# GroupNorm with attention on one core: the first maxima tile is issued ahead of the unit's values in even steps

**Profiler page.** One profiled execution on the slowest core, in us unless ns is written; L12 is line 12 of the kernel. 1 busy time (PEld: TensorE's weight loads), 2 busy tenths in 40 slices (PEclk: granted clock), 3 DMA queues, 4 the chain that ended last, 5 costly groups with the idle time before them and its releaser, 6 DMA issues.

```text
span 3402.1 us, 101092 instructions
## 1 busy us (share of the span) xinstructions
PE 3281.0 (96%) x40728; PEld 2034.6 (60%) x40728; DVE 2277.1 (67%) x4066; ACT 2751.1 (81%) x4094; POOL 2543.7 (75%) x2235
## 2 busy tenths in 40 slices
PE   2899999999999999999999999999999999999998
PEld 1455666666666666666665666666666665666665
DVE  7666766767667676766767767676766767666664
ACT  4688888888888888888888888788888888788786
POOL 5477777777777777777777777777777777777776
PEclk6999999999999999999999999999999999999999
DMA  3477887888888797887888888788788888777786
GB/s 105 92 148 135 159 158 152 158 157 159 146 163 158 146 168 147 158 156 154 162 150 163 148 161 161 146 165 151 154 161 152 161 152 162 148 146 148 136 152 130
DMA packets 1343506, 512.66 MB, mean 151 GB/s; under 512 B 1242432, under 2 KB 1291584, under 8 KB 1343040
## 3 DMA queue, kind: packets, MB, share of 16 engines
q1 hardware_dynamic: 1343040, 506.19, 78.6%
HBM read 69.74 MB, written 33.55 MB: 30 GB/s over the span
## 4 chain that ended last, share of the span: by engine, by line
PE 83%; DVE 6%; POOL 4%; ACT 2%; issue 2%; DMA 2%; SPq 1%; DVEq 0%; ACTq 0%; POOLq 0%
PE G L494 15%; PE F L573 12%; PE G L622 9%; PE G L524 8%; PE M L536 7%; PE O L579 6%; PE O L581 6%; PE O L580 6%; PE S L553 6%; PE S L554 6%; DVE mx L1062 2%; POOL flo L1412 2%; POOL plo L1405 2%; DMA qk<-mxs 1%; ACT fhi L869 1%
## 5 line engine op out<-in xcount | busy, mean ns | idle before, releaser
L1412 POOL TENSOR_TENSOR flo<-f,fhi 128x512 f16<-128x512 f32 x1024 | 1172.2, 1166 | 442.3 <-ACT f L871 412.9
L1405 POOL TENSOR_TENSOR plo<-p,phi 128x512 f16<-128x512 f32 x1024 | 1198.6, 1171 | 373.0 <-ACT p L860 370.4
L1052 DVE TENSOR_REDUCE fmx<-F 128x1 f32<-128x1024 f32 x512 | 626.8, 1224 | 559.5 <-PE F L573 559.5
L1062 DVE TENSOR_REDUCE mx<-M 128x1 f32<-128x512 f32 x1016 | 700.0, 689 | 434.3 <-PE M L536 433.0
L860 ACT ACTIVATE phi<-S 128x512 f16<-128x512 f32 x1024 | 623.7, 609 | 445.8 <-PE S L554 445.6
L494 PE MATMUL G<-xh,wT 128*128 128x512 f16 x3072 | 759.2, 380 | 6.5 <-DVE xh L1026 6.5
L860 ACT ACTIVATE p<-S 128x512 f32<-128x512 f32 x1024 | 625.4, 611 | 0.0
L869 ACT ACTIVATE fhi<-F,fbias 128x1024 f16<-128x1024 f32 x512 | 573.1, 1119 | 6.4 <-DVE fbias L1054 5.5
L871 ACT ACTIVATE f<-F,fbias 128x1024 f32<-128x1024 f32 x512 | 577.6, 1128 | 0.0
L573 PE MATMUL F<-qk 128*128 128x512 f16 x2048 | 526.0, 379 | 2.2 <-ACT f L871 2.2
L579 PE MATMUL O<-vb,phi 128*128 128x65 f16 x4096 | 476.9, 194 | 4.0 <-POOL plo L1405 3.0
(11 more groups left out here) (133 smaller groups left out, 5418.3 us busy)
## 6 DMA issues: line engine op xcount, KB each, us to landing
xin<-in_x_dram SPq DMA_DIRECT2D x64, 512.0 KB, 4.2
qk<-qkhi SPq DMA_DIRECT2D x256, 128.0 KB, 3.3
qk<-qkhi SPq DMA_DIRECT2D x512, 64.0 KB, 2.1
yb<-in_x_dram SPq DMA_DIRECT2D x60, 512.0 KB, 3.9
out_dram<-yb SPq DMA_DIRECT2D x60, 512.0 KB, 3.2
qk<-qklo SPq DMA_DIRECT2D x128, 128.0 KB, 3.2
qk<-qklo SPq DMA_DIRECT2D x256, 64.0 KB, 2.4
fhiT<-fhi SPq DMA_TRANSPOSE x512, 3.3
```

The costliest lines, as they stand in the source:

```text
L1052: nc.vector.tensor_reduce(fmx[:, n % 2:n % 2 + 1], F[:, :], AX.X, ALU.max, negate=True).then_inc(f_max, 1)
L1062: nc.vector.reduce_max(mx2[:, t, half:half + 1], bank[:, :], AX.X).then_inc(reduced, 1)
L1405: nc.gpsimd.tensor_tensor(plo[:, s % 2, :], p32[:, s % 2, :], phi[:, s % 2, :], ALU.subtract).then_inc(plo_done, 1)
L1412: lo = nc.gpsimd.tensor_tensor(flo[:, n % 2, cols], f32[:, cols], fhi[:, n % 2, cols], ALU.subtract)
```

**Starting point.**

| what | value |
|---|---|
| time, median of 3 runs | 3403.39 us (3402.55 to 3405.98) |
| the profiled execution: time, span | 3403.86 us, 3402.1 us |
| busy: TensorE, ScalarE, GpSimd, VectorE | 96%, 81%, 75%, 67% |
| chain of waits: TensorE, VectorE, GpSimd, ScalarE | 83%, 6%, 4%, 2% |
| mean granted TensorE clock | 0.991 |
| TensorE idle before L536, released by VectorE L1062 | 21.5 us |
| the same in the window from 110 to 340 us, which holds most of the first image | 17.5 us, 22 times |

**Task.**

```python
# x: (16, 512, 32, 32) f32, 8 heads of 64 channels, 32 groups, N = 1024 positions
x_norm = group_norm32(x, gamma, beta)
qkv = jnp.einsum('oc,bchw->bohw', w_qkv, x_norm) + b_qkv[None, :, None, None]
q, k, v = jnp.split(qkv, 3, axis=1)          # each reshaped to (b, H, d, n)
attn = jnp.einsum('bhdn,bhdm->bhnm', q, k) * d ** (-0.5)
attn = jax.nn.softmax(attn, axis=-1)
out = jnp.einsum('bhnm,bhdm->bhdn', attn, v).reshape(b, c, h, w)
return x + jnp.einsum('oc,bchw->bohw', w_proj, out) + b_proj[None, :, None, None]
```

**Change tried.** In the steps that have both, the first maxima tile is issued before the unit's values instead of after them. These are steps 8, 10, 12 and 14. Steps 0, 2, 4 and 6, which have no maxima tile, keep their order. No instruction is added or removed.

```diff
                 if in_steps(s):
                     scores(s)
-                if t % 2 == 0 and in_units(n - TURNED):
+                late_unit = t % 2 == 0 and in_units(n - TURNED)
+                if late_unit and t not in MAX_TILES:
                     unit_values(n - TURNED)
                 if has_next:
                     next_values(g, t, V_LEAD.get(t, ()))
...
                     max_tile(g + 1, i, M)
+                if late_unit and t in MAX_TILES:
+                    unit_values(n - TURNED)
                 if t < QK_NEXT and has_next:
                     for group, part in QK_PARTS.get(t, ()):
                         queries_keys(g + 1, group, part)
```

**Forecast.** TensorE, busy 96% of the span, was taken to bound the kernel. Waiting saved, 0.23 x 60 = 14 us plus 2.5 us in the first image, about 16 to 17 us together, gave 3387 us, range 3378 to 3400.

**Outcome.** Change in run time: -0.36%.

The kernel took 3391.61 us (median of 7 runs, 3388.25 to 3393.65), against 3404.2 us for the kernel before on the same chip (median of 7, 3400.53 to 3405.98). The ratio is 0.9964, with a 95% interval of 0.9952 to 0.9975: 12.6 us, or 0.36%, faster. The profiled execution took 3388.97 us, 14.9 us less than the profiled one of before.

What follows compares the result with a forecast made beforehand.

Steps and rivals of the forecast that it cites:

- TensorE sets the end, and no work is added or removed: Whole kernel: TensorE is busy 96% of the span and carries 83% of the wait chain; only its waiting time can be gained.
- Steps 12 and 14 gain 0.09 us each per pair: Second maxima tile of steps 12 and 14 no longer waits for the first's reduction: about 0.09 us each, over 60 pairs.
- Step 10 gains nothing: Step 10 of a head pair: 18 projection matmuls between the tiles already hide the reduction, so no gain.
- Step 8 gains perhaps 0.05 us: Step 8 of a head pair: perhaps 0.05 us gained, since VectorE reaches its reduction without idling.
- The first image gains 2.5 us: First image, steps 8 and 12, no output projection between the tiles: second tile 0.3 us sooner, 8 times, 2.5 us.
- The early tile may have to wait for the reduction of the step before: Step 8 margin only 0.2 us; 0.5 us lost in each of 64 pairs gives about 3418 us; slower by over 0.2%: 0.07.

**Why the prediction held, and where its sum was off.**

The main cause is the one that was forecast. Every pair of heads goes through 16 steps; each step from 7 to 14 computes two tiles of scores from which VectorE takes the row maxima. The two share one bank, and the second could not start before VectorE had reduced the first. In steps with only four projection matmuls between the tiles, the second started 1.17 us after the first where the matmul spacing allows 1.08. With the first tile ahead of the 24 matmuls of the unit's values, the reduction runs under them, and steps 8, 12 and 14 fell from 2.91 to 2.82 us. In the traces that is 16.8 us in images 2 to 16, with 3.9 us from the first image; 5.3 us were given back in other steps, which leaves the 15.4 us by which the traces differ. That it is the reduction and not the place of the matmul was shown by reducing only half of the columns: in the old order the three steps fell to 2.82 us as well, and with this short reduction the new order made them only 0.5 us shorter together, instead of 16.8. The Trainium skill says in "Perfetto Trace Analysis", section "Matmuls", that independent matmul groups should rotate through different banks so that the evacuation of one overlaps the matmuls of the next; here all eight banks are in use, and the change gets the overlap by order instead.

Point by point:

- TensorE sets the end, and no work is added or removed: it held. TensorE is busy 96% in both, and only waiting went.
- Steps 12 and 14 gain 0.09 us each per pair, 10.8 us in all: measured 5.3 and 5.9 us, 11.2 us.
- Step 10 gains nothing: it held from the second image on, 2.95 us in all the kernels; reordering it alone gave a ratio of 1.0 (0.9991 to 1.001). In the first image its new order made step 11 shorter by 1.5 us, which the prediction did not see.
- Step 8 gains perhaps 0.05 us, since VectorE reaches its reduction without idling: this term was mis-sized. Step 8 gained 0.09 us like the others, 5.6 us instead of 3. Whether VectorE idled ahead of the reduction doesn't matter: before, the second tile started 0.06 us after the reduction's end in step 8 as in steps 12 and 14. The distance between the tiles grew from 1.17 to 1.81 us with the 24 matmuls in it, and from the second image on the reduction ended 0.39 us ahead of the second tile in the median, never less than 0.12 us.
- The first image gains 2.5 us, 0.3 us in each of its steps 8 and 12: measured 3.9 us, but not where it was put. Step 12 gained 1.7 us. Step 8 gained 0.8 us, in two of the four pairs, and step 9 lost the same there. Step 11 gained 1.5 us and step 14 gained 1.0 us (0.7 of it in one pair), which the sum did not have. That this term came out near its size was in part luck.
- The early tile may have to wait for the reduction of the step before, 3418 us: this did not come about. In the very pair that the prediction took its margin from, the weight load of the early tile did wait for that reduction, but only 0.16 us and under a running matmul: the scores matmul started at 1714.69 and the tile at 1714.91, one spacing later.
- Giving back was not in the sum at all, and this is the step that failed: the local gains came to 20.7 us, more than the 16 to 17 forecast, and the net gain to 15.4 in the traces and 12.6 in the medians. The traces lost 1.5 us in step 9 and 1.2 us in step 2 of the second pairs. In step 9 the cause is shown: VectorE, fed sooner in step 8, starts its subtraction of two operands in SBUF while GpSimd's still has 0.60 us to run, and takes 1.14 instead of 0.71 us; with step 8 left in the old order it took 0.71 us and step 9 its old 3.91. The Trainium skill, "SBUF — State Buffer", section "SBUF: two separate sides", calls the port pair that VectorE and GpSimd share an exclusive lock: of a VectorE operation with two SBUF inputs and a GpSimd one that reads SBUF, the first to start keeps it for its whole instruction and the other blocks. The traces agree, but for a constant: the subtraction took 0.43 us longer, not 0.60, and in all six traces the loss is what GpSimd had left less 0.13 to 0.14 us. In step 2 of the second pairs the values matmuls wait for GpSimd's subtraction, 0.17 us where it was 0.08. This came with steps 12 and 14, and not with step 10 alone; that GpSimd is the later one there, so that what TensorE gains ahead of it is lost again, is argued, and which link of GpSimd's chain holds it was not tried.
- The first pairs' step 7, where TensorE sometimes waits ahead of its first tile, in part for the DMA of the keys, was 2.4 us longer in the trace after. With steps 12 and 14 alone reordered it was 0.4 us shorter, with step 10 alone 1.7 us shorter. It scatters between executions, and no part of the result is put down to it. So of the 5.3 us given back in the traces, 2.7 have a place that comes with the change, and 2.4 are this scatter.

The predicted 3387 us lies 4.6 us below the measured 3391.61, inside the range of 3378 to 3400.

**What to carry to other kernels.**

When two tiles share one bank and cannot have two, put independent work that TensorE has anyway between them, and price it by the distance from the first matmul to the second against the matmul spacing, not by TensorE's idle time: the idle ahead of these tiles fell by 4.3 us, while the steps gained about 20 before anything was given back. Then ask what the engine that is now fed sooner runs into: here a subtraction of VectorE slid under one of GpSimd's and took 60% longer. A larger wait of this kind is still in the kernel: with a reduction 0.27 us shorter, step 9 became 0.26 us shorter, almost three times the 0.09 us that this change took from a step.

**What was not expected of the hardware.**

VectorE's subtraction of two SBUF operands (128x512, output 16 bits) took 0.71 to 0.73 us when it began 0.99 us into GpSimd's 1.16 us subtraction, and 1.14 us when it began 0.56 us into it. In the six traces together 352 of these subtractions began with 0.16 to 1.05 us of GpSimd's instruction still to run and ended before its next one: each took 0.68 us plus what GpSimd had left, less 0.13 to 0.14 us. With GpSimd idle, 48 of them took 0.68 to 0.69 us. VectorE's busy time rose from 2277.1 to 2307.6 us with the same instructions; 24.4 us of that are this one line. Busy time of an engine can therefore grow without more work, here by a shift of 0.43 us. It can shrink as well: in the first image the same subtraction in step 10 of the second and third pair fell from 1.32 to 0.68 us.
